# Token choice: router logits moved ahead of the first expert product; the last layer's first statistics moved into the stage before it

## The edit

Four things. In `token_choice` (stages d and f) the logits of both units come directly after the transposes and ahead of the first up product, and ScalarE makes `xT` ahead of `xh`, unit by unit. For stage f the statistics and the inverse deviation of unit 0 are computed in stage em, after that unit's last residual sum. Four constant products are added in stage ec after the last product of probabilities and values, and two in stage em after its first transposes.

```diff
 # token_choice
-            for u in range(UNITS):
-                layernorm_rstd(pool, T, tmp, s_var, s_rstd, tiles(u), u)
+            for u in range(known, UNITS):
+                layernorm_rstd(pool, T, tmp, s_var, s_rstd, tiles(u), u - known)
...
             turn_x(0)
             keep_warm(pe, T, ps_h[:, 0, :], 2)
             turn_x(1)
+            route(0)
+            route(1)
             for m in range(NU + 1):
                 if m < NU:
-                    up(m, None if m else route)
+                    up(m)
...
             for u in range(UNITS):
                 act.wait_ge(s_tp, u + 1)
+                act.activation(xT[:, u, :], ps_g[:, u, :], ACT.Copy).then_inc(s_xT, 1)
                 act.activation(xh[:, u * UW:(u + 1) * UW], ps_g[:, u, :], ACT.Copy).then_inc(s_xh, 1)
-            for u in range(UNITS):
-                act.wait_ge(s_xl, u + 1)
-                act.activation(xT[:, u, :], ps_g[:, u, :], ACT.Copy).then_inc(s_xT, 1)
...
+            for u in range(known, UNITS):
+                layernorm_stats(dve, T, st, tmp, s_stats, s_var, tiles(u), u - known)
             for u in range(UNITS):
-                layernorm_stats(dve, T, st, tmp, s_stats, s_var, tiles(u), u)
-            for u in range(UNITS):
-                dve.wait_ge(s_rstd, u + 1)
+                if u >= known:
+                    dve.wait_ge(s_rstd, u - known + 1)
 # attention, TensorE, last quad of heads (stage ec only)
                     weigh_values(q)
+                    if kept and q == NQUADS - 1:
+                        keep_warm(pe, T, bank_s[0], 4)
 # project_and_mlp
                 for u in range(NU) if k else (LAST,):
+                    if k and u == LAST:
+                        layernorm_rstd(pool, T, tmp_next, s_vnext, s_rnext, slice(0, UT))
...
             turn(0)
             turn_result()
+            keep_warm(pe, T, ps_h[:, 0:2, :].rearrange("p c w -> p (c w)"), 2)
...
                 if u:
                     norm2(u - 1)
+                if u == UT // MT:
+                    layernorm_stats(dve, T, st_next, tmp_next, s_snext, s_vnext, slice(0, UT))
+            dve.wait_ge(s_rnext, 1)
 # program
-        token_choice(nc, "f", ..., store=(...))
+        token_choice(nc, "f", ..., store=(...), known=1)
```

More of the change, by code:

```diff
@@ L270, in load_stack, with token_choice @@
     sp.dma_start(raw[:, 1, :].rearrange("p (c d) -> p c d", c=FC), S["weights"][k][1]).then_inc(done, 16)
-def token_choice(nc, tag, T, router, S, gate_rows, first_time, pool_late=None, loads=(), store=None):
+def token_choice(nc, tag, T, router, S, gate_rows, first_time, pool_late=None, loads=(), store=None, known=0):
     x, mean, rstd, ident = T["x"], T["mean"], T["rstd"], T["ident"]
@@ L364, in route, with up @@
                 ins.then_inc(s_lg, 1)
-            def up(m, between=None):
+            def up(m):
                 e, i = divmod(m, UNITS)
@@ L380, in up @@
                     ins.then_inc(s_up[half], 1)
-                    if between:
-                        between(half)
             def turn_gates():
@@ L1148, in project_and_mlp @@
         s_var, s_pow = ([n.sem(f"{k}{i}") for i in range(2)] for k in ("var", "pow"))
+        st_next, tmp_next = n.sb("st_next", [P, TILES, 6]), n.sb("tmp_next", [P, 2, TILES])
+        s_snext, s_vnext, s_rnext = (n.sem(k) for k in ("stats_next", "var_next", "rstd_next"))
         block = ctx.enter_context(nc.Block())
@@ L1873, in program @@
             project_and_mlp(nc, "em", T, a_all, rows, bias["one"], mlp)
-        token_choice(nc, "f", T, router1, S, A["gate_rows"][1], False, store=(out.rearrange("b (c p) d -> p (b c) d", p=P), s_out))
+        token_choice(nc, "f", T, router1, S, A["gate_rows"][1], False, store=(out.rearrange("b (c p) d -> p (b c) d", p=P), s_out), known=1)
 def kernel(**inputs):
```

## What the kernel has to compute

```python
def _L1_ffn_ref(x, shared_up, shared_down, routed_up, routed_down, router_w):
    # 1 shared expert, 8 routed experts, top 2; 128 -> 512 -> 128
    def _expert(x, w_up, w_down):
        return gelu(x @ w_up, approximate=False) @ w_down
    shared_out = _expert(x, shared_up[0], shared_down[0])
    probs = softmax(x @ router_w)
    top_k_prob, top_k_idx = top_k(probs, 2)
    gates = einsum('bsk,bske->bse', top_k_prob, one_hot(top_k_idx, 8))
    for e in range(8):
        routed_out = routed_out + gates[..., e:e + 1] * _expert(x, routed_up[e], routed_down[e])
    return shared_out + routed_out + x
...
x = x + 0.5 * _L0_ffn_ref(_layernorm(x), ...)   # stage a
x = x + _L0_attn_ref(_layernorm(x), ...)        # stage b
x = x + 0.5 * _L0_ffn_ref(_layernorm(x), ...)   # stage c
x = x + 0.5 * _L1_ffn_ref(_layernorm(x), ...)   # stage d
x = x + _L1_attn_ref(_layernorm(x), ...)        # stages ec (attention) and em (its projection and MLP)
x = x + 0.5 * _L1_ffn_ref(_layernorm(x), ...)   # stage f
```

## Baseline

| what | value |
|---|---|
| median of three timed runs | 643.57 us |
| the profiled execution: its time / its span | 641.82 us / 640.0 us |
| stage d: its first constant product, first up product, first product of the second unit's up | 253.64, 260.90, 269.11 us |
| stage f: the same | 515.82, 523.06, 531.28 us |
| statistics of one unit on VectorE in stage f (first to next unit's first) | 516.12 to 517.92 us |
| 12 products of the first up, with the two sets of logits between them, stage f | 523.06 to 527.8 us |
| step from one 512-column product to the next at a granted clock of 1.0 (stage f, 538 us) | 0.23 us |
| the same step right after the wait of 3.51 us (stage f, 532 us) | 0.43 us |
| TensorE / VectorE / ScalarE busy over the span | 552.5 / 460.7 / 372.9 us |

### Profiler output for the unedited kernel

One profiled execution on the slowest core, in us unless ns is written; L12 is line 12 of the kernel. 1 busy time (PEld: TensorE's weight loads), 2 busy tenths in 40 slices (PEclk: granted clock), 3 DMA queues, 4 the chain that ended last, 5 costly groups with the idle time before them and its releaser, 6 DMA issues. The chain is left out here.

```text
span 640.0 us, 9976 instructions; the slowest of 8 cores (633.1 to 640.0 us)
## 1 busy us (share of the span) xinstructions
PE 552.5 (86%) x3520; PEld 456.5 (71%) x3520; DVE 460.7 (72%) x1122; ACT 372.9 (58%) x560; POOL 154.9 (24%) x146
## 2 busy tenths in 40 slices
PE   4399888999835997799999987999997977999996
PEld 3399867777525996567888856888875756788884
DVE  3859776777466586659999967676863565988885
ACT  2278525766622674567887735666554217777774
POOL 4696762100060362100000964101000110000000
PEclk9989987999965898899999999999998977999999
DMA  7322101101000000034524000101000001211111
GB/s 208 92 67 65 35 5 30 34 19 35 1 0 1 2 2 23 11 102 136 132 82 127 0 1 21 30 19 34 17 2 1 1 1 30 72 47 53 34 34 33
DMA packets 27943, 26.18 MB, mean 41 GB/s; under 512 B 4095, under 2 KB 21139, under 8 KB 27894
## 3 DMA queue, kind: packets, MB, share of 16 engines
q1 hardware_dynamic: 27894, 25.54, 14.8%
HBM read 21.27 MB, written 0.59 MB: 34 GB/s over the span
## 5 line engine op out<-in xcount | busy, mean ns | idle before, releaser
L669 DVE CUSTOM_DVE_ANT_0 ec_sums<-ec_ps_s,k_within 128x256 f32<-128x256 f32 x128 | 48.3, 421 | 21.0 <-PE ec_ps_s L850 20.1
L663 DVE TENSOR_REDUCE b_mx<-b_ps_s 128x2 f32<-128x512 f32 x64 | 43.2, 687 | 19.3 <-PE b_ps_s L850 19.3
L1033 ACT ACTIVATE ec_pT<-ec_ps_t 128x512 f32<-128x512 f32 x64 | 38.2, 598 | 31.5 <-PE ec_ps_t L872 30.5
L1033 ACT ACTIVATE b_pT<-b_ps_t 128x512 f32<-128x512 f32 x64 | 38.0, 596 | 21.5 <-PE b_ps_t L863 20.8
L431 ACT ACTIVATE f_h<-f_ps_h 128x1024 f32<-128x1024 f32 x36 | 36.7, 1025 | 18.8 <-PE f_ps_h L261 18.7
L431 ACT ACTIVATE d_h<-d_ps_h 128x1024 f32<-128x1024 f32 x36 | 36.7, 1026 | 14.9 <-PE d_ps_h L261 14.8
L441 ACT ACTIVATE f_hh<-f_h 128x1024 fp32r<-128x1024 f32 x36 | 38.0, 1061 | 6.7 <-DVE f_h L489 6.4
L441 ACT ACTIVATE d_hh<-d_h 128x1024 fp32r<-128x1024 f32 x36 | 37.3, 1057 | 7.3 <-DVE d_h L489 7.1
L863 PE MATMUL b_ps_t<-b_qm,b_kz 128*128 128x256 f32 x128 | 37.5, 327 | 2.9 <-DVE b_qm L677 2.2
L498 DVE TENSOR_TENSOR f_hl<-f_h,f_hh 128x1024 fp32r<-128x1024 f32 x32 | 38.7, 1222 | 0.1
L498 DVE TENSOR_TENSOR d_hl<-d_h,d_hh 128x1024 fp32r<-128x1024 f32 x32 | 37.9, 1221 | 0.3
(11 more groups left out here) (533 smaller groups left out, 1714.4 us busy)
## 6 DMA issues: line engine op xcount, KB each, us to landing
k_rawstack<-in_L_ffn_w SPq DMA_DIRECT2D x12, 256.0 KB, 3.6
k_rawstack<-in_L_ffn_routed_up SPq DMA_DIRECT2D x8, 256.0 KB, 2.9
k_rawstack<-in_L_ffn_routed_down SPq DMA_DIRECT2D x8, 256.0 KB, 3.9
d_gates_wide<-gate_rows SPq DMA_DIRECT2D x8, 256.0 KB, 5.3
d_xT<-gate_rows SPq DMA_DIRECT2D x8, 256.0 KB, 4.6
f_gates_wide<-gate_rows SPq DMA_DIRECT2D x8, 256.0 KB, 3.5
f_xT<-gate_rows SPq DMA_DIRECT2D x8, 256.0 KB, 3.5
b_kz<-b_ks SPq DMA_DIRECT2D x28, 64.0 KB, 2.0
```

Of the source, the lines that this page charges most:

```text
L663: ins = dve.tensor_reduce(mx[:, u, :], ps_s[:, head % 2, :, :], AX.X, ALU.max)
L669: ins = dve.tensor_tensor_reduce(sums[:, head % 2, c, :], ps_s[:, head % 2, c, :], dist["within"][:, c, :], 1.0, LOWEST, ALU.add, ALU.max, ...
L1033: act.activation(pT[:, head % (QUADS * HG), :, :], ps_t[:, head % 2, :, :], ACT.Exp, scale=SM_SCALE).then_inc(sem["probs"], 1)
```

## Forecast, written ahead of the run

The prediction took a serial chain at the start of stages d and f, with TensorE idle before the second up, to set the time. Gains of 4.5 + 2.5 + 0.5 = 7.5 us gave 636.0 us, between 632.5 and 640.0.

## Measured

Run time went down by 1.4%.

The changed kernel takes 634.22 us (median of 4 runs, 633.19 to 635.55) against 643.15 us for the kernel before in the same runs: ratio 0.9862, 95% interval 0.984 to 0.9885, so 8.9 us faster. Ratios here leave disturbed runs out, so a ratio and two medians need not agree exactly.

A forecast was written before the change was run, and what follows sets the result against it.

The forecast's parts named there:

- The chain: Start of stages d and f: with logits first, the last of them end some 3.3 us sooner in stage d.
- The clock: Second up of stages d and f: the clock stays up through it, worth another 1 to 2 us of its 2.4.
- The way to a slower kernel: Stages d and f: narrow logits products lower the clock, first up costs 2.4 us more each; 645.0 us, chance of slower 0.05.
- Stage d: Stage d as a whole: sooner logits and a clock that stays up gain about 4.5 us.
- Stage f: Stage f as a whole: gains 2.5 us, less than d because late constant products cost some 1.6 us.
- moving the statistics: From f to em: saves nothing, since VectorE has no idle time before its last residual sums; 1.8 us only change stage.
- the constants at the start of f: 12 constant products, 4.84 us ahead of the first transpose, now end after the first unit is normalised; cost some 1.6 us.
- The six constants: In ec and em: em's first up falls from 3.00 to near 2.0 us, ec's last transposes lose about 0.5; 0.5 left.
- The sum: Whole kernel: gains of 4.5 in d, 2.5 in f and 0.5 from the six constants make 7.5 us, giving 636.0 us.

## Looking back

### Why the prediction was right

**The main cause.** Computing the logits ahead of the first up shortens the serial chain that leads to the first gelu, and with it goes the wait of TensorE behind which the second up ran at a lower clock. With that order as the only edit (the logits ahead, and `xT`, from which they are made, copied ahead of `xh`) the kernel took 633.54 us against 643.9 us, ratio 0.9843: the whole gain of the change, which measured 0.9862. With everything but that order it was 0.45% slower than the kernel before.

**The chain: forecast 3.3 us, measured 3.6 to 3.7 a stage.** The prediction let the last logits end 3.3 us sooner, and with them the first gelu come sooner. The first gelu of d comes at 10.8 us from the stage's start instead of 14.4, that of f at 10.6 instead of 14.3, and TensorE waits 0.60 us before the second up instead of 3.51. The table load of 1.28 us is still there. The Trainium skill, page "ScalarE: Activation LUTs", section "What ACT_TABLE_LOAD costs", gives about 1283 ns for the load, and the trace agrees; it adds a drain of about 1380 ns to every switch, and this trace shows none: the exponential runs from 524.92 to 525.18, the load begins at 525.19, and the first gelu at 526.49.

**The clock: forecast 1 to 2 us a stage, measured 2.1 to 2.2 at the first down.** The prediction let the second up run at the full clock once TensorE's long wait is gone. That came true, but its worth is a term that was mis-sized: the sum took about 1.2 us for it in d (4.5 less 3.3). The second up now runs at a granted clock of 1.00 from its first product. When the kernel before had its wait filled with 12 constant products, the stretch from the first gelu to the first down of f fell from 6.95 to 4.85 us with the gelu where it was, so this part belongs to the clock. By itself it made the kernel 2.7 us faster; that the shorter chain carries the rest of the 10.1 us is a difference of two runs. The Trainium skill, page "TensorE: Matmul & The Clock Gate", section "HAM oscillation — how this bites in real kernels", describes a wait between two bursts that makes the second run slow; the trace agrees, with the second up at 0.43 us a product after a wait of 3.51 us and at 0.23 us after one of 0.60. The way to a slower kernel that the prediction named, narrow logits products that let the clock fall ahead of the first up, did not come: the granted clock from 521.0 to 526.7 us is 1.00.

**Stage d: forecast 4.5 us, measured 5.15 at the median core.** At its first down d has won 5.8 us. Part of it is lost on some cores behind the spreading of the gates through memory: where VectorE waits 1.8 to 2.0 us for the first of them, d takes 115.0 to 115.5 us, where it waits 4.6 to 5.0 us, 119.4 to 121.7 us. The prediction had no term for that. The wait itself is not new, 1.7 to 4.3 us in the kernel before; but behind it the granted clock from 280 to 300 us was 1.00 on all eight cores there, and is 0.91 on the three cores with the longest wait now. This is read from the traces; why some cores' gates land later, and what the lower clock costs, was not tried.

**Stage f: forecast 2.5 us after the loss from the moved statistics, measured 5.85 in f less 1.85 in em, 4.0.** The prediction held that moving the statistics saves nothing, as they only change their stage, and that the constants at the start of f then hold the first transpose. Both held. With the statistics back in f, em took 26.9 us instead of 28.75 and f 118.3 instead of 117.8, so the move costs 1.35 us of stage time where 1.6 was forecast; the two kernels' times (632.91 and 634.22 us, each beside its own runs of the kernel before) don't part them. In the changed kernel VectorE has the first unit normalised 2.9 us after the start of f instead of 5.0, but the first transpose comes at 4.9 us at the median instead of 5.2. What was too small was the rest of f: the new order alone won 5.2 us there. And 4.5 less 1.6 is 2.9; the sum has 2.5, with no reason given for the other 0.4.

**The six constants: forecast 0.5 us, 0.9 by stage medians, not visible in the time.** Em's first up fell from 3.00 to 1.94 us, as forecast. But on three of eight cores em already took 26.9 to 27.0 us before, so only the others gain, 1.3 us at the median, and ec grew by 0.4 us. With the new order and the constants the kernel took 632.91 us (ratio 0.9818 to 0.9855), with the new order alone 633.54 us (0.9817 to 0.9869): the times don't part them.

**The sum.** 4.5 + 2.5 + 0.5 = 7.5 us gave 636.0 us; the time is 634.22. By stage medians the change won 5.15 + 5.85 - 0.55 - 0.4 = 10.05 us, more than forecast in every term; the kernel's time won 8.9. That the sum came so near is in part luck. The time is that of the slowest core, in the profiled execution one whose d kept next to nothing of the gain (121.7 us, against a median of 121.9 before), and the untouched stages ahead of d ended 1.3 us later at the median core than in the profiled execution before; whether the edits have a part in that is not known.

### What to carry to other kernels

When an engine waits at the head of a long stage, look for the short work that its chain hangs on and put it ahead of the long work that it is mixed with: the narrow products cost 2 us either way, and their place decided 3.6 us a stage. Where TensorE is the engine that waits, count what it does next at the lower clock as well; here that was 2.1 us a stage. Work moved to an earlier stage saves nothing if the engine has no idle time there, and a fixed run of constant products at a stage's start can hide work, so that moving it out frees little: here em grew by 1.85 us and f won 0.5.

### What the runs showed of the hardware that was not expected

- The narrow logits products did not let the clock fall. In the changed kernel transposes, two constant products and 16 products of 8 columns run from 521.0 to 524.0 us, and the granted clock from 521.0 to 526.7 us is 1.00.
- The same 12 constant products at the start of f took 4.3 to 5.5 us, depending on core and run: 4.33 us on one core of the kernel before with its wait filled with constants, 5.46 us with the new order alone. In the changed kernel they hold the first transpose until 4.4 to 5.3 us.
- The spread gates of d land at different times on the 8 cores of one execution: VectorE's wait for them is 1.8 to 5.0 us in the changed kernel and 1.7 to 4.3 us in the kernel before.
- The granted clock can stand below 1.00 while TensorE is never idle: in the kernel with the whole change except the new order, it was busy on one core for all of the 20 us from 280 to 300 us at a mean of 0.86 (80 products; 87 at 1.00 on a core of the kernel before).
